# Layer-2 attention: key, value, query and gate projections in three fp32r passes in place of fp32

**Trace summary.** How to read it: one execution, slowest core, us unless ns; L and a number is a source line. 1 busy time by engine, 2 the same in 40 slices (tenths; PEclk the granted TensorE clock), 3 DMA queues, 4 the chain that set the end, 5 groups by cost and what they waited for, 6 DMA issues and landing times. The chain is left out here.

```text
span 2352.7 us, 37315 instructions
## 1 busy us (share of the span) xinstructions
PE 2034.8 (86%) x12733; PEld 1713.4 (73%) x12740; DVE 1495.6 (64%) x3461; ACT 1127.8 (48%) x2473; POOL 885.0 (38%) x709
## 2 busy tenths in 40 slices
PE   5889967569999899999879998968999995995995
PEld 5788854357777677777659787767999994874784
DVE  6988877557888877777637114754444445564565
ACT  4777746446767667777620553322333331121442
POOL 5666534344454444544400000005224524220762
PEclk9999989889999999999979999979999997887998
DMA  5010000110000000000027001112122314311324
GB/s 191 15 62 15 6 1 1 53 35 9 6 6 10 23 5 10 6 6 5 1 80 249 22 0 64 53 39 82 67 79 95 135 34 112 133 45 38 104 86 146
DMA packets 52572, 125.28 MB, mean 53 GB/s; under 512 B 13028, under 2 KB 28525, under 8 KB 49078
## 3 DMA queue, kind: packets, MB, share of 16 engines
q1 hardware_dynamic: 35222, 95.02, 11.8%
q0 software_dynamic: 6816, 18.62, 2.5%
q10 hardware_dynamic: 10368, 9.44, 1.3%
HBM read 99.59 MB, written 23.48 MB: 52 GB/s over the span
## 5 line engine op out<-in xcount | busy, mean ns | idle before, releaser
L1001 POOL TENSOR_TENSOR c_probs<-c_probs,c_rsums 128x1024 f32<-128x1024 f32 x128 | 242.3, 1894 | 260.6 <-DVE c_rsums L1087 260.6
L1091 DVE TENSOR_TENSOR c_probsT<-bank,c_probsT 128x1024 fp32r<-128x1024 f32 x128 | 156.2, 1220 | 138.7 <-ACT c_probsT L1207 138.5
L1202 ACT ACTIVATE c_probs<-bank,c_negmax 128x512 f32<-128x512 f32 x256 | 174.4, 684 | 45.0 <-DVE c_negmax L1083 44.3
L118 POOL TENSOR_TENSOR rstd<-var,minus_half 128x2 f32<-128x2 f32 (+1 forms) x40 | 32.4, 810 | 424.7 <-DVE var L106 424.1
L1207 ACT ACTIVATE c_probsT<-bank 128x1024 fp32r<-128x1024 f32 x128 | 131.3, 1026 | 84.1 <-PE bank L1341 84.1
L408 POOL TENSOR_TENSOR a_probs<-a_probs,a_rsums 128x1024 f32<-128x1024 f32 x64 | 121.7, 1902 | 119.7 <-DVE a_rsums L479 119.7
L1083 DVE TENSOR_REDUCE c_negmax<-bank 128x2 f32<-128x1024 f32 x128 | 156.1, 1220 | 3.0 <-PE bank L1332 1.1
L1356 PE MATMUL bank<-c_probsT,c_v 128*128 128x256 f32 x1024 | 142.3, 293 | 9.7 <-DVE c_probsT L1091 3.8
L1341 PE MATMUL bank<-ident,c_probs 128*128 128x128 f32 x1024 | 137.2, 278 | 15.2 <-POOL c_probs L1001 8.0
L1356 PEld LDWEIGHTS bank<-c_probsT,c_v 128*128 128x128 f32 x1024 | 130.4, 195 | 20.4 <-issue 11.9
L1341 PEld LDWEIGHTS bank<-ident,c_probs 128*128 128x128 f32 x1024 | 114.6, 142 | 32.7 <-issue 20.2
(11 more groups left out here) (507 smaller groups left out, 6045.2 us busy)
## 6 DMA issues: line engine op xcount, KB each, us to landing
f_w_stage<-in_L_w SPq DMA_DIRECT2D x9, 2176.0 KB, 8.2
d_pieces<-in_L_tw SPq DMA_DIRECT2D x32, 512.0 KB, 4.8
h_w_stage<-in_L_w SPq DMA_DIRECT2D x8, 1024.0 KB, 6.3
x_sorted<-zero SPq DMA_DIRECT2D x1, 4864.0 KB, 21.1
y_sorted<-f_y ACTq DMA_DIRECT2D x38, 128.0 KB, 1.7
f_xs<-x_sorted ACTq DMA_DIRECT2D x34, 128.0 KB, 2.0
c_w_stage<-in_L_w SPq DMA_DIRECT2D x8, 512.0 KB, 4.2
c_ctxT<-in_ctxT SPq DMA_DIRECT2D x16, 256.0 KB, 2.8
```

Source lines behind the costliest of these rows:

```text
L1001: pool.tensor_tensor(probs[:, U % NB], probs[:, U % NB], rsums[:, U % 4].unsqueeze(2).to_broadcast([P, 2, SK]), ALU.mult)\
L1091: dve.tensor_tensor(probsT[:, :, 1, U % TPB], turned_p, probsT[:, :, 0, U % TPB].bitcast(F32), ALU.subtract)\
L1202: act.activation(probs[:, U % NB, par], s_p[U % 2][:, par], ACT.Exp, bias=negmax[:, U % 4, par:par + 1], accum_out=sums[:, U % 4, par:par ...
```

**Starting point.**

- time, median of 3 runs: 2351.98 us (2351.94 to 2353.64)
- profiled execution, its own time: 2354.38 us
- its span: 2352.7 us
- busy share of the span: PE, PEld, DVE, ACT, POOL: 86%, 73%, 64%, 48%, 38%
- first key product to last stretch of the stage: about 1428 to 1548 us
- 1425 to 1440 us: PE busy, granted clock: 11.15 of 15 us, 0.77
- 1466 to 1493 us (one pair): PE, DVE, ACT busy, granted clock: 24.62, 20.13, 11.36 of 27 us, 1.00

**Reference program.**

```python
def _L2_xattn_ref(queries, keys, values, Wq, bq, Wk, bk, Wv, bv, Wg, bg, Wo, bo):
    q = queries @ Wq + bq
    k = keys @ Wk + bk
    v = values @ Wv + bv
    scores = jnp.einsum('bqd,bkd->bqk', q, k)
    attn = jax.nn.softmax(scores, axis=-1)
    context = jnp.einsum('bqk,bkd->bqd', attn, v)
    gate = jax.nn.sigmoid(queries @ Wg + bg)
    return context * gate @ Wo + bo
...
x = x + _L2_xattn_ref(_layernorm(x, axis=-1), ctx_1024, ctx_1024, ...)
x = x + _L2_ffn_ref(_layernorm(x, axis=-1), ...)
```

**Patch.** The weights of the four projections, the context and the transposed tokens are each split into a high part (rounded to fp32r by ScalarE) and a low part (the rest). Each product becomes three fp32r passes through `product_split`: high by high, high by low, low by high. The low parts are subtracted by VectorE for weights and tokens and by GpSimd for the context. Scores, probabilities by values and the output projection stay fp32.

```diff
         def _(sp):
             for i in range(B // 2):
                 for a in range(2):
-                    sp.wait_ge(ctx_used[a], i + 1)
+                    if i:
+                        sp.wait_ge(ctx_ready[a], i)
...
         def _(pool):
-            with pool.Fori(0, B // 2) as i:
-                layernorm_pool(pool, sh, stats_ready, rstd_ready, i, n=2 * TPB)
+            def low_context(i):
+                for a in range(2):
+                    pool.wait_ge(ctx_high[a], i + 1)
+                    pool.tensor_tensor(ctx_split[:, a, 1], ctxT[:, a], ctx_split[:, a, 0].bitcast(F32), ALU.subtract).then_inc(ctx_ready[a], 1)
+
+            low_context(0)
+            layernorm_pool(pool, sh, stats_ready, rstd_ready, 0, n=2 * TPB)
+            for i in range(B // 2 - 1):
+                low_context(i + 1)
+                layernorm_pool(pool, sh, stats_ready, rstd_ready, i + 1, n=2 * TPB)
...
         def _(dve):
+            def low_weights(n):
+                dve.wait_ge(w_high, n + 1)
+                dve.tensor_tensor(w_split[:, n, 1], nx.w[:, n], w_split[:, n, 0].bitcast(F32), ALU.subtract).then_inc(w_ready, 1)
+
             def do_pair(i, last):
+                for a in range(2):
+                    dve.wait_ge(xnT_high[a], i + 1)
+                    dve.tensor_tensor(x_split[:, a, 1], tiles(xnT_p[a][:], KD), x_split[:, a, 0].bitcast(F32), ALU.subtract)\
+                       .then_inc(xnT_ready[a], 1)
                 if not last:
-                    for a in range(2):
-                        dve.wait_ge(xnT_ps[a], i + 1)
                     norm(i + 1)
...
+            for n in range(2):
+                low_weights(n)
             norm(0)
+            for n in range(2, 4):
+                low_weights(n)
...
         def _(act):
-            act.wait_ge(bias_ready, 1)
+            def high_weights(n):
+                act.wait_ge(nx.loaded, 16 * 5)
+                act.activation(w_split[:, n, 0], nx.w[:, n], ACT.Copy).then_inc(w_high, 1)
+
+            def high_context(i):
+                for a in range(2):
+                    act.wait_ge(ctx_loaded[a], 16 * i + 16)
+                    act.wait_ge(v_ps[a], i)
+                    act.activation(ctx_split[:, a, 0], ctxT[:, a], ACT.Copy).then_inc(ctx_high[a], 1)
...
-                    act.activation(xnT[:, a].rearrange("p c s -> p (c s)"), xnT_p[a][:], ACT.Copy).then_inc(xnT_ready[a], 1)
+                    act.activation(x_split[:, a, 0].rearrange("p c s -> p (c s)"), xnT_p[a][:], ACT.Copy).then_inc(xnT_high[a], 1)
...
                 if not last:
                     keep_k(i + 1)
                     high_early(act, ex, i + 1)
+                if i + 2 < B // 2:
+                    high_context(i + 2)
+
+            for n in range(2):
+                high_weights(n)
+            high_context(0)
+            for n in range(2, 4):
+                high_weights(n)
+            act.wait_ge(bias_ready, 1)
             keep_k(0)
             high_early(act, ex, 0)
+            high_context(1)
...
         def _(pe):
             def project_k(i):
                 for a in range(2):
-                    pe.wait_ge(ctx_loaded[a], i * 16 + 16)
-                    turned(k_p[a], wk, ctxT[:, a]).then_inc(k_ps[a], 1)
+                    pe.wait_ge(ctx_ready[a], i + 1)
+                    turned_split(k_p[a], wk, ctx_split[:, a]).then_inc(k_ps[a], 1)
...
                 for a in range(2):
-                    pe.wait_ge(v_ps[a], i + 1)
-                    pe.sem_inc(ctx_used[a], 1)
                     pe.wait_ge(xnT_ready[a], i + 1)
-                    turned(q_p[a], wq, xnT[:, a]).then_inc(q_ps[a], 1)
-                    turned(g_p[a], wg, xnT[:, a]).then_inc(g_ps[a], 1)
+                    turned_split(q_p[a], wq, x_split[:, a]).then_inc(q_ps[a], 1)
+                    turned_split(g_p[a], wg, x_split[:, a]).then_inc(g_ps[a], 1)
...
+            pe.wait_ge(w_ready, 1)
             project_k(0)
+            pe.wait_ge(w_ready, 2)
             project_v(0)
+            pe.wait_ge(w_ready, 4)
```

More of the change, by code:

```diff
@@ L1654, in sb @@
             return ctx.enter_context(nc.sbuf_tensor("e_" + name, shape, dt))
-        wk, wv, wq, wg, wo = [nx.w[:, n] for n in range(5)]
+        wo = nx.w[:, 4]
+        w_split = sb("w_split", [P, 4, 2, KD, D], F32R)
+        wk, wv, wq, wg = [[w_split[:, n, hl] for hl in range(2)] for n in range(4)]
+        ctx_split, x_split = sb("ctx_split", [P, 2, 2, KD, S], F32R), sb("x_split", [P, 2, 2, KD, S], F32R)
         bq, bk, bg, bgn = [sb(n, [P, KD]) for n in ("bq", "bk", "bg", "bgn")]
@@ L1660, in l2_attention @@
         v, probs, xo = [sb(n, [P, 2, TPB, D]) for n in ("v", "probs", "xo")]
-        ctxT, xnT, qT, kT, gate, probsT, att = [sb(n, [P, 2, KD, S]) for n in ("ctxT", "xnT", "qT", "kT", "gate", "probsT", "att")]
+        ctxT, qT, kT, gate, probsT, att = [sb(n, [P, 2, KD, S]) for n in ("ctxT", "qT", "kT", "gate", "probsT", "att")]
         negmax, sums, rsums = sb("negmax", [P, 2, TPB]), sb("sums", [P, 2, TPB]), sb("rsums", [P, 2, TPB])
-        w_loaded, bias_ready, stats, stats_ready, rstd_ready, xn_ready = semaphores(
-            nc, ctx, "e", "w_loaded bias_ready stats stats_ready rstd_ready xn_ready")
-        (ctx_loaded, ctx_used, xnT_ps, xnT_ready, k_ps, v_ps, q_ps, g_ps, k_ready, v_ready, q_ready, gate_exp, gate_step,
+        w_loaded, w_high, w_ready, bias_ready, stats, stats_ready, rstd_ready, xn_ready = semaphores(
+            nc, ctx, "e", "w_loaded w_high w_ready bias_ready stats stats_ready rstd_ready xn_ready")
+        (ctx_loaded, ctx_high, ctx_ready, xnT_ps, xnT_high, xnT_ready, k_ps, v_ps, q_ps, g_ps, k_ready, v_ready, q_ready, gate_exp, gate_step,
          gate_ready, s_ps, max_ready, exp_ready, sums_ready, probs_ready, probsT_ps, probsT_ready, att_ps, att_ready, out_ps,
          out_read) = zip(*[semaphores(
-             nc, ctx, f"e{a}", "ctx_loaded ctx_used xnT_ps xnT_ready k_ps v_ps q_ps g_ps k_ready v_ready q_ready gate_exp "
+             nc, ctx, f"e{a}", "ctx_loaded ctx_high ctx_ready xnT_ps xnT_high xnT_ready k_ps v_ps q_ps g_ps k_ready v_ready q_ready gate_exp "
              "gate_step gate_ready s_ps max_ready exp_ready sums_ready probs_ready probsT_ps probsT_ready att_ps att_ready "
@@ L1790, in _, with turned_split @@
         def _(pe):
-            for a in range(2):
-                pe.sem_inc(ctx_used[a], 1)
-            pe.wait_ge(nx.loaded, 16 * 5)
+            halves = range(2)
+            def turned_split(out, w, src):
+                for m in range(KD):
+                    ins = product_split(pe, out[:, m * S:(m + 1) * S], [[w[hl][:, c, m * P:(m + 1) * P] for hl in halves] for c in range(KD)],
+                                        [[src[:, hl, c] for hl in halves] for c in range(KD)])
+                return ins
             def turned(out, w, src):
@@ L1809, in project_v @@
                     for t in range(TPB):
-                        ins = product(pe, v_p[a][:, t * D:(t + 1) * D], [ctxT[:, a, c, t * P:(t + 1) * P] for c in range(KD)],
-                                      [wv[:, c] for c in range(KD)])
+                        ins = product_split(pe, v_p[a][:, t * D:(t + 1) * D],
+                                            [[ctx_split[:, a, hl, c, t * P:(t + 1) * P] for hl in halves] for c in range(KD)],
+                                            [[wv[hl][:, c] for hl in halves] for c in range(KD)])
                     ins.then_inc(v_ps[a], 1)
```

**Effect.** About level: a run takes 0.22% less time than it did.

The changed kernel takes 2344.55 us (median of 22 runs, 2337.38 to 2349.44), the kernel before 2350.77 us (22 runs, 2340.35 to 2356.78). The ratio is 0.9978, 95% interval 0.9968 to 0.9989: 5.2 us less, between 2.6 and 7.5. (The two medians differ by 6.2 us; the text goes by the ratio.)

The account below looks back on a forecast made before the run. TensorE was taken to bound layer-2 attention. Gains of 0.4 (pair 0), 1.4 and 1.4 (pairs 1 and 2) and 0.2 (last pair) summed to 3.4 us, giving 2348.6 us, range 2344.5 to 2353.

Parts of the forecast that it names:

- The larger chance, 0.61: Whole program: the changed kernel's time stays within 0.2% of before; faster by over 0.2% had 0.32, slower 0.07.
- The price of a product: Layer-2 attention projections: an fp32 product takes about 0.43 us, three fp32r passes 0.353, saving about 0.077 us a product.
- A pair's gain: Pairs 1 and 2: keys and values save 1.24 us whole, queries and gates lose 1.0 of 1.24; about 1.4 us.
- VectorE's slip: Each pair before the row maximum: layer norm and weight split slip by 1.4 us, just fitting 1.59 us of idling.
- The delays of the start: Stage start: keys start 1.8 us late behind ScalarE copy and GpSimd subtraction, pair 0's queries about 2 us late.
- by the end of pair 0 its savings leave 0.4 of gain: End of pair 0: despite the late start, its savings leave 0.4 us of gain.
- The rival, the lower clock at the queries of every pair: Longer pauses before queries lower TensorE's clock in four pairs, 3 us apiece, ending near 2360 us; slower had 0.07.
- the sum: Attention stage: gains of 0.4 by pair 0's end, 1.4 each in pairs 1 and 2, 0.2 in the last: 3.4 us.

**Why the prediction was right in direction and where it missed.**

Predicted was 2348.6 us, 3.4 less than the 2351.98 of before that were known then, with a range of 2344.5 to 2353. Measured is 2344.55, inside the range by 0.05 us, and 5.2 us less by the ratio. That it lies inside is luck: the stage's own path gained less than forecast, 2.5 us, and what is measured beyond that belongs, as far as the runs show, to a term that the forecast didn't have. The larger chance, 0.61, stood on a change within 0.2%; measured is 0.22%, with 0.2% inside its interval.

The main cause has two parts. The stage's own path is 2.5 us shorter: with products that nobody reads added to all longer waits, so that the clock stays up, it lasts 129.05 us in the kernel before and 125.72 in the changed one, 0.83 of the difference being due to products that only the changed kernel got. The other part is TensorE's clock: the kernel before loses time in its waits, and filling them, with all projections still in fp32, takes 4.7 us off it (ratio 0.9980, 0.9964 to 0.9996), nearly as much as the change does. The changed kernel gains only about 1 us by such products (ratio to the kernel before 0.9973 with them, 0.9978 without, with overlapping intervals), which fits that it loses less to its clock. In the two profiles this part is one product: the last output product ran 6.75 us before and 3.72 after, behind the same 2.80 us of idling.

Point by point:

- The price of a product was nearly right. Three passes were forecast at 0.353 us against 0.43 in fp32; in the projections they start 0.12 us apart, so three take 0.36. The eight query and eight gate products of a pair take 1.06 us less (5.85 in place of 6.91), where 1.24 was forecast. The Trainium skill, FP8 and Floating Point Precision, TensorE Precision Notes, gives true fp32 as four passes, high and low by high and low. By that, three passes in place of four would save a quarter, an estimate of 0.108 of 0.43 us; measured is 0.07, about a sixth.
- A pair's gain was right, in part because two misses cancel. Forecast was that keys and values keep their whole saving of 1.24 us, queries and gates lose 1.0 of 1.24 to VectorE's subtraction, and a pair falls by 1.4 us: it fell by 1.39 (28.96 to 27.57). Behind the output add the queries start 0.83 us later (3.80 in place of 2.97), not 1.0; the forecast's own rows give 1468.88 + 0.69 - 1468.70 = 0.87. That and the smaller saving of 1.06 leave 0.23, where the forecast had 0.24. With keys and values alone in three passes an undisturbed pair fell by 1.16 us. With queries and gates alone it fell by 0.2, read from pairs that met the lower clock with and without the split.
- VectorE's slip was right: its idle time before the row maximum, 1.59 us, was to be all but used up by 1.4 us of slip, and is 0.21.
- The delays of the start were right in size (keys 1.97 us late, forecast 1.8; first queries 1.62, forecast 2). The step that failed is "by the end of pair 0 its savings leave 0.4 of gain": pair 0 ends 0.55 us late. The longer wait (2.74 us) put the first queries on the lower clock, at 0.21 us a pass, until 1444.9. So queries and gates of pair 0, which were to save 1.24 us, took 7.11 us in place of 7.01; keys and values then gave 1.17 of the delay back. Products added in that wait brought pair 0's end forward by 0.83 us.
- The rival, the lower clock at the queries of every pair, came true in pair 0 alone, and cost about 1 us, not 3.
- The term that the sum lacked is the clock in the kernel before. Its last output product stood in that profile at 6.75 us for 16 records, and the forecast took all of the kernel's waits as fixed. The table of before has the stage end at about 1548 us; this product starts at 1546.86 and its last output add at 1553.64, so that table shows next to nothing of it.

How large the clock's part is on average is not settled. By the ratio it is 5.2 - 2.5 = 2.7 us, but the ratio's interval leaves it between 0 and 5, and part of it may lie outside the stage. That the changed kernel meets the lower clock less often fits the profiles: the kernel before with only its last wait filled met it in three pairs in a row, and so did the kernel with fp32 keys and values and split queries and gates; the changed kernel with its last wait filled met it in pairs 0 and 3, and the one with only keys and values split in a single pair. These are single profiles, no rate. Why it should meet it less often is not shown: no run changed a pair's length alone to try whether that decides it.

**What to carry to other kernels.**

Three fp32r passes in place of fp32 shorten a 256-column product by 0.07 us, and only those savings arrive whole whose operands can be split away from the path: behind the first pair the keys and values did so, while queries and gates paid 0.8 of their 1.06 us to the subtraction in front of them. Before pricing a change to a kernel whose engine idles for 2 us or so in each round, look for records at half pace behind those waits: here filling them with products that nobody reads gained about as much as the rewritten projections (4.7 and 5.2 us, with wide intervals). Compare such kernels by the stage with the clock full in both; the whole time scatters by 16 us and hides 2.5.

**What the runs showed of the hardware.**

Behind a wait of 1.84 us and short transposes the next product ran at the lower clock (keys 5.09 us in place of 3.62) in some profiles and not in others: the profile before has the same 1.84 us in every pair and full clock behind them. The Trainium skill, TensorE: Matmul & The Clock Gate, What's actually happening, says that the chip's watch over TensorE's activity runs freely and doesn't start anew with the kernel. The profiles fit that: the low stretches fall on different waits of the same code.

Filling one wait needn't help: with the last one filled, the kernel before took as long as ever (ratio 1.0005), as other waits met the low clock in that profile. Filled in all its longer waits, it showed in its profile no low stretch in the stage but the one at the start.

The whole time's scatter goes with the clock: in 23 runs of the kernel before, the fastest (2339.59 us) had a granted clock of 0.935 over the whole run and the slowest (2355.97) 0.931, and time and clock correlate at -0.70.

GpSimd's subtraction of 128x512 fp32 values took 1.27 us, a VectorE pass of the same shape about 0.7.
